# The input product of a selective scan made by TensorE in PSUM

### What is the reference?

```python
bcd = jnp.einsum('ble,ep->blp', x_, x_proj_w)
Bm = bcd[..., :d_state]
C = bcd[..., d_state:2 * d_state]
dt = jax.nn.softplus(bcd[..., -1:] * dt_w + dt_b)
A = -jnp.exp(A_log)
dA = jnp.exp(dt[..., None] * A)
dBx = (dt * x_)[..., None] * Bm[:, :, None, :]
def step(h, inp):
    dA_t, dBx_t, C_t = inp
    h = dA_t * h + dBx_t
    y_t = jnp.einsum('bdn,bn->bd', h, C_t)
    return (h, y_t)
...
x = x + _layernorm(attn(_layernorm(x)))
x = x + _layernorm(ffn(_layernorm(x)))
```

### Which lines change?

TensorE transposes `w` (`wT`, once per channel group) and the 16 rows of B (`bT`, once per quarter). Diagonal matrices of B's values (`dia`) are built by VectorE for the first quarter and by GpSimd for the others. For each state TensorE multiplies the four 128x128 blocks of the transposed `w` with the diagonals into PSUM (`bx`); the state carried from the quarter before is added as a one-column product in the first column. The scans run over two states (1,024 elements) and read their second operand in PSUM; `outer` works in place. PSUM now has two two-bank tiles for `bx`, three banks for all other users, and `ps_y`; the wait before each use follows the bank's holder before. The plan puts two instead of three routed pieces into each step from step 213 on, and what does not fit goes behind the scans.

```diff
-    s = run([(0, e, 0, 0) for e in range(3, NE)], each(192 + 21, 3))
+    s = run([(0, e, 0, 0) for e in range(3, NE)], each(192 + 21, 2))
...
+                if step <= LAST:
+                    self.bank[task] = (n_ring % 3,)
+                    n_ring += 1
...
-            def dbx(step):
...
-                v.tensor_mul(bv[:, step % 2, :, 2:T + 2], wdt[:, s_ % 2, :].unsqueeze(1).broadcast_to((128, 4, T)),
-                             brep[:, 4 * j:4 * j + 4, :]).then_inc(v_dbx, 1)
...
+            def scan(n):
+
+                k, e = n // 2, n % 2
+                v.wait_ge(p_b, n + 1)
+                v.wait_ge(a_a, n + 1)
+                if k >= 3 and e == 0:
+                    v.wait_ge(p_y, k - 2)
+                v.tensor_tensor_scan(hv[:, k % 3, 2 * e:2 * e + 2].rearrange("p n t -> p (n t)"),
+                                     av[:, k % 2, 2 * e:2 * e + 2].rearrange("p n t -> p (n t)"),
+                                     XB[e][:].rearrange("p n t -> p (n t)"), 0.0,
                                      AL.mult, AL.add).then_inc(v_scan, 1)
...
+                v.tensor_mul(hv[:, k % 3], hv[:, k % 3], crep[:, 4 * j:4 * j + 4, :]).then_inc(v_hc, 1)
...
                 if 0 <= step < LAST:
...
+                    scan(2 * step)
+                if step == 0:
+                    diag_b(3)
+                if 1 <= step <= LAST and (step - 1) // 64 < NQ - 1:
+                    keep(step - 1)
+                if 0 <= step < LAST:
+                    if step % 4 == 1 and step + 3 < LAST:
+                        weigh((step + 3) // 4)
+                    scan(2 * step + 1)
...
+                if 1 <= step <= LAST:
+                    outer(step - 1)
...
+            def diag_b(q, j):
+
+                g.wait_ge(p_b, 2 * (64 * (q - 1) + 60 + j) + 2)
+                g.wait_ge(a_fev, od.f[("bT", q)] + 1)
+                for n in range(4 * j, 4 * j + 4):
+                    for b in range(4):
+                        inst = g.tensor_scalar(dia[:, n, b * 128:(b + 1) * 128], k_eyh, bts[:, b, n:n + 1], None, AL.mult)
+                inst.then_inc(g_dia, 1)
...
+            def bx(n):
+
+                k, e = n // 2, n % 2
+                s_, j = k // 4, k % 4
+                q = s_ // 16
...
+                if n >= 2:
+                    t.wait_ge(v_scan, n - 1)
+                for m in range(2):
+                    at = 4 * j + 2 * e + m
+                    for b in range(4):
+                        inst = t.matmul(XB[e][:, m, b * 128:(b + 1) * 128], wbt[:, s_ % 2, b * 128:(b + 1) * 128],
+                                        dia[:, at, b * 128:(b + 1) * 128], start=True, stop=(q == 0 or b > 0))
+                        if q >= 1 and b == 0:
+                            t.matmul(XB[e][:, m, 0:1], k_eyh, x0[:, s_ % 2, at:at + 1], start=False, stop=True)
+                inst.then_inc(p_b, 1)
...
+            for step in steps:
+                first, second = parts(plan.pe.get(step, []))
+                if 2 <= step <= LAST + 1:
+                    ysum(step - 2)
+                if 0 <= step < LAST - 1:
+                    bx(2 * step + 2)
+                tasks(first)
+                if 0 <= step < LAST - 1:
+                    bx(2 * step + 3)
+                tasks(second)
+                if step == -1:
+                    bx(0)
+                    bx(1)
```

More of the change, by code:

```diff
@@ L174, in make_plan @@
     p.put(p.act, -1, "ev_xproj", 0)
+    p.put(p.pe, -1, "bT", 0)
+    p.put(p.act, -1, "ev_bT", 0)
+    for j in range(3):
+        p.put(p.dve, -1, "dia", 0, j)
+    p.put(p.dve, -1, "w", 0)
     for g in range(4):
@@ L178, in make_plan @@
     p.put(p.act, 1, "siluz", 0, 0)
+    for s_ in range(4 * NG):
+        n = 4 * s_ - 3 if s_ else -1
+        p.put(p.act, n, "dt", s_)
+        p.put(p.pe, n + 1 if s_ else n, "wT", s_)
+        p.put(p.act, n + 2 if s_ else n, "ev_wT", s_)
     for q in range(NQ + 1):
@@ L200, in make_plan @@
                 for half in range(2):
-                    p.put(p.pe, t - 1 + half, "op", q - 1, half, tb)
-                    p.put(p.act, t + half, "ev_op", q - 1, half, tb)
+                    p.put(p.pe, t + half, "op", q - 1, half, tb)
+                    p.put(p.act, t + 1 + half, "ev_op", q - 1, half, tb)
                 p.put(p.dve, t, "st2", q - 1, tb)
@@ L233, in make_plan @@
                     p.put(p.act, n + 3, "silux", q + 1, g // 4)
-            p.put(p.pe, o + 57, "xproj", q + 1)
-            p.put(p.act, o + 58, "ev_xproj", q + 1)
+            p.put(p.pe, o + 53, "xproj", q + 1)
+            p.put(p.act, o + 54, "ev_xproj", q + 1)
+            p.put(p.pe, o + 55, "bT", q + 1)
+            p.put(p.act, o + 56, "ev_bT", q + 1)
+            for j in range(4):
+                p.put(p.pool, o + 61 + j, "dia", q + 1, j)
             for g in range(4):
@@ L278, in make_plan, with parts @@
     return p
-F_KINDS = ("lnT", "xin", "conv", "zin", "xproj", "op", "x3T", "cwT")
+F_KINDS = ("lnT", "xin", "conv", "zin", "xproj", "bT", "wT", "op", "x3T", "cwT")
 T_KINDS = ("logit", "rank", "mT")
+COST = {"op": 16, "xproj": 16, "xin": 8, "zin": 8, "w1": 8, "w2": 8, "comb": 10, "conv": 4}
+def parts(tasks):
+    total, done, cut = sum(COST.get(t[0], 2) for t in tasks), 0, 0
+    while cut < len(tasks) and 2 * done < total:
+        done += COST.get(tasks[cut][0], 2)
+        cut += 1
+    return tasks[:cut], tasks[cut:]
 class Order:
@@ L296, in __init__ @@
                 self.step[task] = step
+                if step <= LAST:
+                    self.bank[task] = (n_ring % 3,)
+                    n_ring += 1
+                elif task[0] in F_KINDS:
+                    self.bank[task] = (len(self.f) % 2,)
+                elif task[0] in T_KINDS:
+                    self.bank[task] = (2,)
+                elif task[0] == "w1":
+                    self.bank[task] = (4 + task[2] % 2,)
+                elif task[0] == "w2":
+                    self.bank[task] = (6 + task[3],)
+                else:
+                    self.bank[task] = ((0, 1), (6, 7), (4, 5))[task[2] % 3]
+                self.tenant[task] = [holder.get(k) for k in self.bank[task]]
+                for k in self.bank[task]:
+                    holder[k] = task
                 if task[0] in F_KINDS:
@@ L680, in load_c @@
                     sy.wait_ge(v_hc, 64 * (q - 1) + 60 + j + 1)
+                elif j == 0:
+                    sy.wait_ge(d_wxs, 64)
                 sy.dma_start(crep[:, 4 * j:4 * j + 4, :],
@@ L825, in sp_prog @@
                     n_unit += 1
-                while n_dg < 48 and n_dg // 16 == q_ and r_ >= (26 + 3 * (n_dg % 16) // 2 if q_ else 20 + 2 * (n_dg % 16)):
+                while n_dg < 48 and n_dg // 16 == q_ and r_ >= (26 + 5 * (n_dg % 16) // 4 if q_ else 20 + 7 * (n_dg % 16) // 4):
                     load_dg(n_dg)
                     n_dg += 1
-                if q_ < NQ - 1 and r_ == 59:
+                if q_ < NQ - 1 and r_ == 55:
                     store_bc(q_ + 1)
[L831 to L836, removed]
+                if q_ < NQ - 1 and r_ == 58:
+                    load_dt(q_ + 1)
+                if step < LAST - 4 and r_ >= 62:
+                    load_c(q_ + 1, r_ - 62)
+                if 1 <= q_ < NQ and r_ in (0, 1):
+                    load_c(q_, 2 + r_)
                 if 1 <= q_ < NQ:
@@ L866, in sp_prog @@
                         n_xt += 1
-                    if tb < 2:
-                        store_x3(NQ - 1, tb)
+                if step > LAST and step - LAST in (7, 9, 11, 13):
+                    store_x3(NQ - 1, (step - LAST - 7) // 2)
                 for task in MOE_AT.get(step, []):
@@ L982, in pool_prog @@
                         scatter(task[1], task[2])
+                    elif task[0] == "dia":
+                        diag_b(task[1], task[2])
+                if step == LAST + 1:
+                    g.wait_ge(p_b, 2 * LAST)
+                    g.dma_start(k_b2, e_b2).then_inc(d_b2, 16)
         def dve_prog(v):
@@ L1136, in scans @@
[L1136 to L1145, removed]
-                                     AL.mult, AL.add).then_inc(v_scan, 1)
@@ L1148, in outer, with diag_b @@
[L1148 to L1152, removed]
+            def diag_b(j):
+                if j == 0:
+                    v.wait_ge(a_fev, od.f[("bT", 0)] + 1)
+                    v.wait_ge(p_f, od.f[("xin", 0, 7)] + 1)
+                    v.wait_ge(d_wxs, 64)
+                for n in range(4 * j, 4 * j + 4):
+                    for b in range(4):
+                        inst = v.tensor_scalar(dia[:, n, b * 128:(b + 1) * 128], k_eyh, bts[:, b, n:n + 1], None, AL.mult)
+                inst.then_inc(v_dia, 1)
@@ new lines, in weigh @@
+            def weigh(s_):
+                q, g = s_ // 16, s_ % 16
+                v.wait_ge(a_dt, s_ + 1)
+                v.wait_ge(a_sx, 4 * q + g // 4 + 1)
+                if s_ >= 2:
+                    v.wait_ge(p_f, od.f[("wT", s_ - 2)] + 1)
```

(165 more changed lines are left out.)

172 lines of the change are left out of this document (63 added, 109 removed).

### What does the profiler show before the change?

The page is one execution under the profiler, slowest core; times in us unless marked ns, Lnnn a source line. Parts: engine busy times, 40 slices in busy tenths (PEclk is TensorE's granted clock), DMA queues, the critical chain, the costliest instruction groups (busy, mean ns, idle before and its releaser), DMA issues.

```text
span 2525.0 us, 29195 instructions; the slowest of 8 cores (2493.9 to 2525.0 us)
## 1 busy us (share of the span) xinstructions
PE 1555.5 (62%) x7736; PEld 757.0 (30%) x7736; DVE 1914.8 (76%) x1558; ACT 1568.9 (62%) x2879; POOL 374.4 (15%) x302
## 2 busy tenths in 40 slices
PE   3624345455474655445646577657878767679995
PEld 1201111111132211112322243224444433246662
DVE  1286999999999999999799999989898993310003
ACT  5634865655688576647786687586677754244443
POOL 0000000000000500000005011001764420212220
PEclk9857577767787777667867788778999988889998
DMA  9497444443644556585723144243466637789975
GB/s 201 129 154 113 107 93 109 112 87 106 191 133 109 82 122 132 98 179 110 176 65 94 40 158 171 83 143 93 162 229 237 218 125 260 230 277 314 309 241 214
DMA packets 83119, 391.91 MB, mean 155 GB/s; under 512 B 21356, under 2 KB 30188, under 8 KB 55176
## 3 DMA queue, kind: packets, MB, share of 16 engines
q0 software_dynamic: 26272, 183.69, 31.5%
q1 hardware_dynamic: 56680, 206.28, 25.3%
HBM read 420.42 MB, written 123.64 MB: 215 GB/s over the span
## 4 chain that ended last, share of the span: by engine, by line
issue 33%; PE 24%; DVE 15%; DMA 13%; ACT 11%; another core or an unknown queue 2%; DVEq 1%; POOL 1%; SPq 0%; ACTq 0%; POOLq 0%
PE ps_y L1636 6%; DVE abv L1154 5%; PE ps_a L1665 5%; PE ps_c L1682 4%; DMA scr_y<-ysc,sinfo 4%; DVE hv L1143 4%; PE ps_f L1546 3%; ACT abv L1440 3%; PE ps_f L1584 2%; DMA bcrep<-scr_bc 1%; DMA wa<-scr_e 1%; DMA scr_x<-xt 1%; DMA wr<-scr_out 1%; PE ps_f L1560 1%
## 5 line engine op out<-in xcount | busy, mean ns | idle before, releaser
L1143 DVE TENSOR_TENSOR_SCAN hv<-abv 128x2056 f16<-128x2056 f16 x256 | 1136.6, 4440 | 49.6 <-ACT abv L1440 31.1
L1440 ACT ACTIVATE abv<-ds,kc 128x512 f16<-128x512 f16 x1024 | 654.4, 711 | 68.5 <-DVE hv L1143 49.8
L1636 PE MATMUL ps_y<-abv,km 128*128 128x512 f16 x1024 | 357.5, 484 | 503.6 <-DVE abv L1154 503.4
L1133 DVE TENSOR_TENSOR abv<-ds,bcrep 128x2048 f16<-128x2048 f16 x256 | 309.3, 1208 | 63.2 <-PE ps_y L1636 47.5
L1154 DVE TENSOR_TENSOR abv<-hv,bcrep 128x2048 f16<-128x2048 f16 x256 | 312.2, 1220 | 3.9 <-DMA bcrep<-scr_bc 3.9
L1636 PEld LDWEIGHTS ps_y<-abv,km 128*128 128x128 f16 x1024 | 102.7, 111 | 691.4 <-issue 647.9
L1546 PE MATMUL ps_f<-xlnT,wr 128*128 128x512 bf16 x896 | 250.9, 434 | 30.1 <-ACT zr L1322 16.0
L1682 PE MATMUL ps_c<-wa,hT 128*128 128x512 bf16 x800 | 197.1, 399 | 33.0 <-ACT hT L1406 16.8
L1028 DVE BATCH_NORM_STATS2 bst<-ps_f 128x6 f32<-128x512 f32 x6 | 4.2, 698 | 268.8 <-PE ps_f L1702 268.8
L1406 ACT ACTIVATE hT<-ps_a,b 128x256 bf16<-128x256 f32 x304 | 126.1, 470 | 126.0 <-PE ps_a L1665 125.2
L1633 PE MATMUL ps_y<-xr,dd 128*128 128x512 f16 x64 | 30.8, 482 | 233.3 <-DVE zr L1161 197.7
(11 more groups left out here) (230 smaller groups left out, 1931.8 us busy)
## 6 DMA issues: line engine op xcount, KB each, us to landing
wa<-scr_e POOLq DMA_DIRECT2D x68, 1024.0 KB
scr_e<-e_w POOLq DMA_DIRECT2D x30, 2048.0 KB, 13.9
wr<-scr_in SPq DMA_DIRECT2D x24, 1024.0 KB, 8.3
bcrep<-scr_e SPq DMA_DIRECT2D x20, 1024.0 KB
bcrep<-scr_bc SPq DMA_DIRECT2D x32, 512.0 KB, 7.9
xt<-x SPq DMA_DIRECT2D x30, 512.0 KB, 5.0
wr<-scr_out SPq DMA_DIRECT2D x14, 1024.0 KB, 8.6
wa<-scr_e SPq DMA_DIRECT2D x12, 1024.0 KB
```

What stands on the lines that cost most here:

```text
L1133: v.tensor_mul(bv[:, step % 2, :, 2:T + 2], wdt[:, s_ % 2, :].unsqueeze(1).broadcast_to((128, 4, T)), brep[:, 4 * j:4 * j + 4, :]).then_in ...
L1143: v.tensor_tensor_scan(hv[:].rearrange("p n t -> p (n t)"), av[:, step % 2].rearrange("p n t -> p (n t)"), bv[:, step % 2].rearrange("p n ...
L1440: inst = s.activation(av[:, step % 2, n, 2:T + 2], dtv[:, s_ % 2, :], ACT.Exp, scale=k_a[:, g, 4 * j + n:4 * j + n + 1])
L1636: inst = t.matmul(YB[:], k_eyh, bv[:, step % 2, n, 2:T + 2], start=False, stop=(j == 3 and n == 3))
```

### What were the times without the change?

| | |
|---|---|
| time, median of 3 runs (lowest, highest) | 2533.83 us (2529.21, 2538.06) |
| span of the profiled execution, slowest core | 2525.0 us |
| spans of the 8 cores | 2493.9 to 2525.0 us |
| busy: VectorE (DVE) / ScalarE (ACT) / TensorE (PE) / GpSimd (POOL) | 1914.8 / 1568.9 / 1555.5 / 374.4 us |
| starts of the first and the last of the 256 scans | 114.6 and 2076.0 us |
| mean granted TensorE clock, slowest core | 0.802 |

### What was expected?

The prediction took the vector engine to bound the scan phase. From 2534 us it subtracted 259 us for the steps and added 60 us given back, forecasting 2335 us, 8 in 10 between 2250 and 2440.

### What happened to the run time?

Faster: a run takes 2.6% less time than it did.

The changed kernel is faster: the ratio of its time to that of the kernel before is 0.9737, 95% interval 0.9705 to 0.977; the medians are 2489.61 us and 2535.94 us. These medians also hold executions in which one die's cores ran at a lower clock; the ratio leaves those out. The profiled execution has a span of 2461.6 us where the one before had 2525.0 us, 63.4 us less. The forecast was 199 us less, so about a third of it came.

What follows compares the result with a forecast made beforehand.

Steps and rivals of the forecast that it cites:

- quarter borders: At three quarter borders in the scan phase, GpSimd's making of new diagonals was to cost about 15 us.
- first scan: Before the scan phase, building the first diagonals was to delay the start of scanning by about 10 us.
- The work taken from VectorE: In the 256 steps, dropping the product with B was to save 1.01 us a step net, 259 us in all.
- Two scans over 1,024 elements from PSUM: In each step, splitting the 2,056-element scan was to keep its rate and add one fixed cost, an estimated 0.15 us.
- If the idle time stays: Condition on the step falling from 7.69 to about 6.68 us: the vector engine's waits in the scan phase remain unchanged.
- TensorE's load: In the steps, products add about 1.4 us, a routed piece of about 1.8 us leaves; load near 5.5 us, under 6.7.
- The feared case: TensorE at its lower clock exceeds 8 us a step, scans wait for PSUM, about 2620 us; chance of slower 0.09.
- The work moved behind the scans: About 34 routed pieces, 60 us of TensorE work, go after the last scan, partly filling waits, so about 35 us.

### Why was the prediction wrong?

The direction was right, the size was not: 2335 us were forecast, 199 us less than before; 63 us came between the profiled executions, and the measured time lies above the stated range of 2250 to 2440 us. Of the 136 us that are missing, 100 lie in the 256 steps (244 forecast with 15 for the quarter borders, 144 came) and 49 behind them (35 forecast, 84 came); an earlier first scan gave 18 back, and the end took 5 more.

*The work taken from VectorE* was sized well, even a little low. The forecast had 259 us less in the 256 steps, for the product with B that VectorE no longer makes; VectorE's busy time in them fell by 294 us (1825.5 to 1531.1). Two scans over 1,024 elements from PSUM take 2 x 2.279 = 4.56 us where the one over 2,056 took 4.44; 0.15 us more was expected, 0.12 came.

*"If the idle time stays"* is the step that failed: the forecast took the step's 7.69 us, subtracted the work, and kept VectorE's old waits without a reason. That these waits doubled is the main cause of the outcome. VectorE's idle time in the steps went from 142 to 293 us, 151 us more, so the steps fell by 144 us and not by 259. The trace shows for what: 193.5 us of the new kernel's waits end with a decay row of ScalarE (an exp that the scan multiplies by), 31.1 us did before. ScalarE has as much to do in the steps as before (1319.7 us busy before, 1301.7 after), but there is less time for it, and its list is served in order: where a silu with its table loads, or a step size and a norm, stand between two pairs of decay rows, the pairs came 6.3 and 7.9 us apart, and the scans behind them waited 3.0 and 5.0 us. The forecast named ScalarE only by a mean load, 121 of 200 us, and had no term for its lateness in single steps.

The runs bear that out, and show its limit. With the decay rows made one step earlier in ScalarE's list and nothing else changed, the ratio fell from 0.9737 to 0.9527 (53 us), and the wait for those rows from 193.5 to 4.9 us. That shows that the order of ScalarE's list costs 53 us; the idle time in the steps fell with it from 293 to 244 us. The rest was not ended by any one edit. In a kernel that uses the first quarter's diagonals in all quarters, and so lacks GpSimd's (0.9654), letting the scans read constant rows instead of ScalarE's gave 0.9388, letting them read a constant instead of TensorE's products gave nothing (0.9656), and both gave 0.9362, with ScalarE's and TensorE's work kept and 204 us idle left, most of it for step sizes, norm rows and sums over the states. So ScalarE's decay rows are the first of the waits, not the only one. That VectorE then waits in turn for whichever of ScalarE's and TensorE's lists is behind is read from these waits; no run cuts the links that are left. What less work on ScalarE, a faster list of norms or silus, would give back was not tried either.

*TensorE's load* was judged rightly in kind: the sixteen products and four one-column products of a step were put at 1.4 us, and in the timeline a half of them takes about 0.66 us (642.59 to 643.25, at a granted clock of 1.00), 1.3 us a step. The feared case, TensorE at its lower clock above 8 us a step, did not come: the steps took 7.1 us on average, and their granted clock rose from 0.77 to 0.85 while TensorE's busy share rose from 58 to 73%. The products do end 83.5 us of the scans' waits in the changed kernel; where that link was cut, in the kernel without GpSimd's diagonals, these waits were 47.4 us and their end made it no faster.

*The work moved behind the scans* was under-priced. The change puts two instead of three routed pieces into a late step; the forecast let 25 of the moved 60 us hide in waits and counted 35 us. The stretch from the scans to the second half's experts grew by 84 us (152.2 to 236.1). With three pieces per step put back it was 53 us shorter, so the moved pieces hid little; but the steps then grew by 57 us, and the ratio was 0.9761 instead of 0.9737, no difference that the intervals show. The move itself is thus about neutral, and 31 us of the longer stretch are open. The trace of the kernel with three pieces has, in this stretch, 17.0 us of TensorE waiting for ScalarE's evictions of the last projection (4.7 before) and 31.5 us of it waiting for routed rows read back from memory into one of the tiles that hold them (21.4 before); the differences add up to 22 of the 31 us. This was read, not tested.

*The small terms.* The three quarter borders, where GpSimd makes new diagonals, were put at 15 us; leaving these diagonals out gave 21 us by the ratios, whose intervals only just meet (0.9705), and 30 us in the traces' steps. The first scan was expected 10 us later and came 8.4 us earlier (106.2 against 114.6 us); no run tested why.

### What carries over to other kernels?

When work is taken from the busiest engine, don't carry its old idle time into the sum: look at the stretches in which the next engines are already close behind, and count there how far apart an in-order list puts two things that the busiest engine needs. An engine with room in the mean (ScalarE was busy 71% of the steps here) can still be late in the steps that hold its norms, evictions and table loads. First reorder the list of the engine that the waits name, which here gave 53 us, and expect the next wait behind it.

Work moved out of a full stretch is paid where it lands; only a run with the move undone tells whether both sides cancel, as they did here.

### What did the runs show of the hardware?

GpSimd needs 593 ns (median) for one 128x128 product of the identity with a column of scalars, VectorE 247 ns (median) for the same form. A step's sixteen blocks are 9.5 us on GpSimd at that pace, longer than a mean step of 7.1 us, so its diagonals come late at a border; TensorE waited 34.5 us for them in all. Two lines of the kernel after (minimum, median and maximum in ns, first and last start):

```profile
L993 POOL TENSOR_SCALAR bcrep<-km,bts x192: 592/593/1670, 504.3 to 1502.5; 128x128 f16<-128x128 f16 x192
L1183 DVE TENSOR_SCALAR bcrep<-km,bts x64: 228/247/255, 92.6 to 110.8; 128x128 f16<-128x128 f16 x64
```

The scan's rate hardly depends on where its second operand lies: 2.23 ns an element over 1,024 from PSUM in f32 (2279 ns), 2.16 ns over 2,056 from SBUF in f16 (4440 ns), and 2284 ns (median) over 1,024 where a kernel gave the scans a constant SBUF operand. The Trainium skill, "DVE: opcode table, instruction layouts, handler registers and perf-mode slots", section "6. Datapath and trigger behaviour", says that the built-in scan routes its result back to an earlier stage and runs at half throughput. That sentence does not speak of the operand's source, and the three durations do not contradict it; no run here shows what the full throughput would be.
